# Final feed-forward: half of the gelu scaling moved from ScalarE to GpSimd

## The edit

`scale_2` of ScalarE now does columns 0 to 1023 alone. GpSimd has a `scale_2` of its own for columns 1024 to 2047, with the same multiply and add, and a new semaphore s_rndp, on which VectorE's `round_2(t, 1)` waits. On GpSimd the scaling of tile t comes ahead of the product of tile t + 4, for every t.

```diff
@@ gpsimd
-            for m in range(4, NT):
+            def product_1(m):
                 r = r1tok[:, m * C:(m + 1) * C]
                 pool.wait_ge(s_t1, m + 1)
                 if m == 4:
...
                 st.mark(g.tensor_tensor(out=t1[:, m % 2], in0=t1[:, m % 2], in1=r, op=ALU.mult))
                 st.settle()
                 g.tensor_tensor(out=r, in0=r, in1=t1[:, m % 2], op=ALU.add).then_inc(s_y1, 1)
+
+            def scale_2(t):
+
+                a = t % 2
+                pool.wait_ge(s_amax, t + 1)
+                g.tensor_scalar(gel[:, a, 1024:2048], gel[:, a, 1024:2048], sc[:, a, 6:7], MAGIC, ALU.mult, ALU.add
+                                ).then_inc(s_rndp, 1)
+
+            for t in range(NT):
+                scale_2(t)
+                if t + 4 < NT:
+                    product_1(t + 4)
@@ scalar
-            def scale_2(t, h):
+            def scale_2(t):
                 a = t % 2
                 act.wait_ge(s_amax, t + 1)
-                a_(gel[:, a, h * 1024:(h + 1) * 1024], gel[:, a, h * 1024:(h + 1) * 1024], ACT.Identity,
+                a_(gel[:, a, 0:1024], gel[:, a, 0:1024], ACT.Identity,
                    scale=sc[:, a, 6:7], bias=magic[:, 0:1]).then_inc(s_rnd, 1)
...
                 if t >= 1:
-                    scale_2(t - 1, 0)
+                    scale_2(t - 1)
                 if t + 2 < NT:
                     scaled_1(t + 2)
                 if t < NT:
                     gelu(t, 2)
-                if t >= 1:
-                    scale_2(t - 1, 1)
                 if t < NT:
                     gelu(t, 3)
@@ vector
             def round_2(t, h):
                 a = t % 2
-                dve.wait_ge(s_rnd, 2 * t + h + 1)
+                dve.wait_ge(s_rndp if h else s_rnd, t + 1)
```

More of the change, by code:

```diff
@@ L283, in build @@
         s_rnd = sem("s_rnd")
+        s_rndp = sem("s_rndp")
         s_q2 = sem("s_q2")
```

## The computation

```python
def _bitlinear(x, w):                      # x: (4, 512, d), w ternary
    rms = rsqrt(maximum(mean(w * w), 1e-5))
    w_quant = clip(round(w * rms), -1.0, 1.0) / rms
    scale = 127.0 / maximum(max(abs(x), axis=-1, keepdims=True), 1e-5)
    x_quant = clip(round(x * scale), -128.0, 127.0) / scale
    return einsum('bsd,fd->bsf', x_quant, w_quant)

h = _bitlinear(x, w1)                      # 512 -> 2048
h = gelu(h, approximate=False)
out = _bitlinear(h, w2)                    # 2048 -> 512
```

## The kernel as it stood

| | |
|---|---|
| median of 3 runs | 649.6 us (649.25 to 651.03) |
| profiled execution | 650.89 us, span 649.2 us |
| busy over the span | TensorE 88%, VectorE 73%, ScalarE 53%, GpSimd 52% |
| granted TensorE clock, mean | 0.984 |
| the changed stage | about 519 us to the end |
| VectorE's reciprocal of the scale (L1417), two tiles in a row | 581.08 and 587.81, 6.73 us apart |
| ScalarE's scaling of a half (L912), 560 to 600 us | 1236 ns each, x12 |
| VectorE's round_2 (L1424), the same stretch | 683 ns each, x12 |
| GpSimd's product, second operation (L687), the whole span | 1269 ns each, x12 |

### One profiled run, no edit

How to read it: one execution, slowest core, us unless ns; L and a number is a source line. 1 busy time by engine, 2 the same in 40 slices (tenths; PEclk the granted TensorE clock), 3 DMA queues, 4 the chain that set the end, 5 groups by cost and what they waited for, 6 DMA issues and landing times.

```text
span 649.2 us, 7197 instructions
## 1 busy us (share of the span) xinstructions
PE 570.5 (88%) x1843; PEld 268.7 (41%) x1854; DVE 471.0 (73%) x604; ACT 344.4 (53%) x565; POOL 337.1 (52%) x330
## 2 busy tenths in 40 slices
PE   0008999999999978999999999999999877999996
PEld 0004444445445433444544545544444332444443
DVE  4897997997966666999998999401111078999983
ACT  5254745646532223656657523246551369899872
POOL 5886674865753735777767674601104843433200
PEclk9999999999999979899999999999999969999999
DMA  6546466364402732366667974976413954766753
GB/s 231 175 139 237 162 206 215 113 225 149 130 16 76 253 125 97 111 203 190 187 167 239 290 227 143 326 274 206 131 48 58 172 103 81 121 147 122 152 116 114
DMA packets 75734, 105.15 MB, mean 162 GB/s; under 512 B 43504, under 2 KB 43632, under 8 KB 72240
## 3 DMA queue, kind: packets, MB, share of 16 engines
q1 hardware_dynamic: 59440, 67.98, 34.4%
q0 software_dynamic: 9488, 24.39, 15.7%
q10 hardware_dynamic: 6768, 12.32, 5.5%
HBM read 72.43 MB, written 22.54 MB: 146 GB/s over the span
## 4 chain that ended last, share of the span: by engine, by line
PE 62%; DVE 11%; issue 10%; POOL 9%; ACT 4%; DMA 3%; POOLq 0%; ACTq 0%; DVEq 0%
PE bank L1085 20%; PE bank L1127 11%; PE bank L1197 7%; PE bank L1163 7%; PE bank L971 4%; PE bank L1065 4%; PE bank L1000 4%; DVE both L1251 3%; PE bank L1048 3%; POOL both L580 2%; DVE fwd L1230 2%; POOL both L585 2%; DVE fwd L1233 2%; POOL slot_rows L619 2%; DMA wexp<-in_expert_w_dram 1%
## 5 line engine op out<-in xcount | busy, mean ns | idle before, releaser
L1085 PE MATMUL bank<-wexp,work 128*128 x368 | 167.2, 598 | 2.8 <-issue 1.9
L1251 DVE RECIPROCAL both<-both 128x512 f32<-128x512 f32 x32 | 107.1, 3348 | 7.9 <-POOL both L580 7.9
L1085 PEld LDWEIGHTS bank<-wexp,work 128*128 128x128 f32 x368 | 68.8, 192 | 82.3 <-issue 82.3
L568 POOL TENSOR_TENSOR src<-src,kT 128x512 f32<-128x512 f32 x32 | 40.6, 1269 | 96.5 <-ACT src L706 87.5
L1127 PE MATMUL bank<-wexp,work 128*128 x184 | 82.7, 592 | 0.0
L1277 DVE SCALAR_TENSOR_TENSOR work<-work,bank 128x512 f32<-128x512 f32 x39 | 26.6, 681 | 75.0 <-ACT work L725 74.9
L1163 PE MATMUL bank<-region,wexp 128*128 128x512 bf16 x250 | 60.5, 391 | 5.5 <-ACT wexp L906 3.9
L1048 PE MATMUL bank<-region,wexp 128*128 128x512 f32 x128 | 59.6, 609 | 0.0
L1197 PE MATMUL bank<-region,wexp 128*128 128x512 bf16 x251 | 57.3, 379 | 1.8 <-DVE wexp L1432 1.6
L1065 PE MATMUL bank<-region,wexp 128*128 128x512 f32 x128 | 57.6, 592 | 0.0
L725 ACT ACTIVATE work<-bank 128x512 f32<-128x512 f32 x39 | 23.2, 594 | 64.6 <-PE bank L1085 37.2
(11 more groups left out here) (160 smaller groups left out, 1019.3 us busy)
## 6 DMA issues: line engine op xcount, KB each, us to landing
wexp<-in_expert_w_dram SPq DMA_DIRECT2D x24, 1024.0 KB, 7.1
slot_rows<-work SPq DMA_DIRECT2D x24, 256.0 KB, 3.8
work<-slot_rows ACTq DMA_DIRECT2D x23, 256.0 KB, 4.0
slot_out<-work ACTq DMA_DIRECT2D x23, 256.0 KB, 4.6
kT<-in_ft_dram SPq DMA_DIRECT2D x19, 256.0 KB, 2.6
tx<-in_xt_dram SPq DMA_DIRECT2D x16, 256.0 KB, 3.0
work<-in_w1t_dram SPq DMA_DIRECT2D x16, 256.0 KB, 3.2
work<-in_w2t_dram SPq DMA_DIRECT2D x16, 256.0 KB, 3.8
```

The lines of the kernel that those rows point to most:

```text
L568: g.tensor_tensor(out=src[:, 1], in0=src[:, 0], in1=kT[:, n % 3], op=ALU.mult).then_inc(s_pre, 1)
L1085: last = mm(ps[:, :], xeT[:, s % 2, k, :], wexp[:, bass.ds(at + (m_ * KC + k) * F, F)], start=k == 0, stop=k == KC - 1)
L1251: v_.reciprocal(h_den, h_den).then_inc(s_rec, 1)
```

## Timing with the edit

New time over old: 1.0065, so slower.

The changed kernel takes 654.4 us against 649.6 us, medians of 9 runs each; the ratio is 1.0065 (95% interval 1.0047 to 1.0084), so it is slower, by 4.2 us by the ratio and 4.8 us by the medians. The profiled execution has a span of 653.0 us, against 649.2 us.

What follows compares the result with a forecast made beforehand. It took TensorE as the bound and VectorE as the next; 6 to 14 us over 11 tiles, less about 3 us back, made +3 to +11 us, likeliest +8, so 657.6 us, range 651.8 to 665.0.

Steps and rivals of the forecast that it cites:

- VectorE as the next bound behind TensorE: Final feed-forward: TensorE busy 19.89 of 20 us, VectorE 19.37, with about 0.2 us free in a tile of some 6.8.
- ScalarE off the path: Final feed-forward: ScalarE gives away 1.23 us a tile that, the last tile apart, nobody waits for.
- GpSimd's scaling of 1024 columns: GpSimd, each tile: estimated 1.3 to 1.5 us, at twice the 0.76 us of the 512-column form, beginning when the scale is ready.
- The products pushed into VectorE's rounds: GpSimd's two 1.27 us products move from 586.17 to about 589.5 and run to 592, where VectorE rounds.
- The hold of the first round by the first product: VectorE's first round_2 operation of a tile (L1424) ends some 0.3 to 0.5 us behind the first product.
- The hold by the second product: VectorE's round_1 (L1403) or second round_2 operation (L1424) ends 0.6 to 1.25 us behind the second product.
- 0.36 us won back at the one-column tensor_tensor of the scale: VectorE's 128x1 operation (L1414) takes 0.52 us beside GpSimd, 0.16 us without; 0.36 us is won back.
- About 3 us given back: Slack ahead of TensorE and the last four tiles, without product and with a shorter ScalarE chain, return about 3 us.
- the extra time per tile over 11 tiles: VectorE needs 0.5 to 1.3 us more per tile; over 11 tiles with a product, 6 to 14 us.
- The likeliest case: Whole kernel: +8 us, within a sum of +3 to +11 us, for 657.6 us.
- The strongest case for the other side: Rounds not held, TensorE stays the bound, last tile saves about 1 us: 648.7 us; chances 0.07 faster, 0.10 within 0.3%.

## Looking back

### Why the prediction was right in its direction and mechanism, and too high by 3 us

The main cause of the measured +4.8 us (649.6 to 654.4 us, ratio 1.0065, interval 1.0047 to 1.0084): in the new order GpSimd's two product operations of a tile (those that make the stage's input) come behind the scaling, and the second one runs when VectorE wants to do round_1, its rounding of 512 columns of the stage's input. round_1 took 1.49 us instead of 0.42, in each of the 12 tiles with a product. That made VectorE, which had hardly any idle time, the bound: from tile 3 to tile 12 it needs 7.52 us a tile instead of 6.74. TensorE, which had set the time with 6.91 us a tile, now waits for VectorE and takes 7.52 us too, for nine tiles (+5.5 us), and its busy time fell from 19.89 to 18.55 of 20 us. With the products' place alone moved, and all scaling left on ScalarE, the kernel took 655.2 us; with the change whole but the products ahead of the scaling it took 647.7 us; with the products left out and the scaling on GpSimd, 646.2 us. So the place of the products costs the time and the scaling's move does not.

Point by point:

- VectorE as the next bound behind TensorE, nearly without idle time: right. Its busy time stays at 19.4 of 20 us, and now it sets the tile interval.
- ScalarE off the path, with nobody waiting for its second scaling except in the last tile: not right in the first tiles. There VectorE waited 0.52 or 0.53 us for it in each of three tiles, and 0.35 us in two of the late ones.
- GpSimd's scaling of 1024 columns at an estimated 1.3 to 1.5 us: it took 1.12 us, less than twice the 0.76 us mean of the 512-column form. The mean was a poor base: in the trace of the kernel before the median of that form is 0.61 us and single ones take up to 1.11.
- The products pushed into VectorE's rounds: right, both the cause and the instructions that meet.
- The hold of the first round by the first product, forecast 0.3 to 0.5 us: 0.07 us. The shorter scaling lets the first product end 0.2 us after the round begins, instead of in its middle or later.
- The hold by the second product, forecast 0.6 to 1.25 us on round_1 or the second half of round_2: 1.07 us, on round_1. The GpSimd operation itself waited 0.33 us for the round ahead of it, then held the next one.
- 0.36 us won back at the one-column tensor_tensor of the scale, which now meets no product: right, 0.16 us instead of 0.52. The net is 1.07 + 0.07 - 0.36 = 0.78 us a tile, which is 7.52 - 6.74.
- About 3 us given back, from the slack ahead of TensorE and in the last four tiles: right in size, 3.1 us. The last three intervals gave 2.5 us. In the kernel before VectorE had run ahead, at 6.74 us against TensorE's 6.91, and waited for it there. With only the products moved, and ScalarE's chain as long as before, these intervals gave 1.6 us, so the shorter chain can account for some 0.9. The other 0.6 us came at a place that was not named, ahead of the first scale, where the one-column operation took 0.16 instead of 0.60 us.

The step that was mis-sized is the extra time per tile over 11 tiles (12 have a product). The likeliest case, 8 us, took about 1 us for each, 11 in all; the traces show 7.7 us over 12 intervals, eight of 0.78 us, one of 1.15 (the last tile with a product, which replaced an interval without one) and three of only 0.11 us. In those three VectorE has no output to finish yet, and in the kernel before it waited some 0.5 us in each for ScalarE's second scaling; that wait went away with the change and, with the gain at the one-column operation (0.4 us there), hid most of the hold. The prediction had not looked at those tiles apart. The measured time lies inside the range of 651.8 to 665.0 us.

The strongest case for the other side was a time of 648.7 us: no round held, TensorE the bound, and about 1 us saved by the last tile's shorter ScalarE chain. Once the products are out of the way the kernel does take less than before, 646.2 to 647.7 us, but the gain is larger and lies elsewhere. TensorE was not the bound for the whole stage in the kernel before. In the first tiles VectorE and ScalarE were, 6.74 us a tile, each waiting for the other (VectorE 0.52 us for the second scaling, ScalarE 0.70 to 0.75 us for the scale), and with the one-column operation held for some 0.4 us. With the products ahead of the scaling these tiles come 5.7 us apart, and TensorE's run of matmuls without a gap begins 2.0 us earlier in the stage, as much as the medians differ (649.8 to 647.7 us).

The Trainium skill, "SBUF — State Buffer", section "Who interferes with whom", says that a VectorE tensor_scalar in a two-port mode and a GpSimd operation exclude each other for a whole instruction. The traces agree, as far as the turns go: round_1 ended 0.28 us after the product operation's end, and that operation had itself been lengthened by 0.33 us. In which mode the rounds ran no run here shows by itself. The same section says that tensor_reduce never contends on trn2. The traces agree here too: the 1024-column reduction takes 1.21 us beside GpSimd's operations and 1.21 us in a late tile of the kernel before, when GpSimd has nothing left to do.

### What to carry to other kernels

When work is moved to GpSimd, list what it pushes back in GpSimd's own order, and lay the pushed instructions against VectorE's sequence. Here the moved operation was harmless and the two behind it cost 1% of the kernel (654.4 against 647.7 us); swapping two statements turned +0.65% into -0.3%. A VectorE instruction's duration is worth comparing with that of the same form elsewhere: one column that takes 0.52 us, or 512 columns that take 1.49 us, are mostly waiting, and the profile counts it as busy time. And where an engine looks full, read each engine's pace tile by tile, in the first tiles too: TensorE at 19.89 of 20 us was the bound in the steady part, and the 2 us that could be won lay in the tiles before it.

### What the hardware showed that was not expected

- The two engines take turns under contention. VectorE had instructions ready back to back, and GpSimd's waiting operation still got in between two of them: the first round ended at 563.78, the product that had started at 563.31 ran until 564.91, and round_1, which had started at 563.70, came last. So one GpSimd operation can cost VectorE nearly its full length (1.07 of 1.27 us), and here the second one, close behind the first, was the dear one.
- The hold goes the other way as well. With the products ahead of the scaling, a product recorded at 554.00 us and a round recorded at 554.04 met, and the product was held, 1.85 instead of 1.27 us, while the round took its usual 0.68. Why the round went first there stays open.
- GpSimd scales 1024 columns in 1.12 us, ScalarE in 1.24 us. For this operation GpSimd is no slower here.
